# A gated cross-attention and mixture-of-experts layer on one core: earlier loads on another queue, idle products at the start, and two batches' norms in a later stage

## The chip, the cores and the metric

The kernel runs on one core of a Trainium2 chip. The metric is the device time of one execution in microseconds. The engines are TensorE (PE; its weight loads are listed as PEld), VectorE (DVE), ScalarE (ACT), GpSimd (POOL) and SyncE (SP). SP computes nothing: it issues transfers, in order. ACT and POOL issue some too.

## The reference, cut to what matters

The input is x (8 batches of 512 tokens, 256 channels), a context (8 × 1601 × 128), two gates and the weights.

```python
y = attention(layernorm(x)) : 16 heads of 16 channels
    softmax(q k^T / 4, causal) v  +  softmax(qc kc^T / 4) vc      # kc, vc from the context
x = x + tanh(g_xattn) * (y @ Wp + bp)
xf = layernorm(x).reshape(4096, 256)
for j in range(2):
    residual = xf
    gate = xf @ router_W[j] + router_b[j]
    _, ids = top_k(gate + gate_bias[j], 2)                        # 2 of 6 experts
    weights = softmax(where(selected, gate, -inf))
    h  = xf @ exp_Wup + exp_bup                                   # each expert
    h  = silu(h @ exp_Wg + exp_bg) * h
    eo = h @ exp_Wdown + exp_bdown
    s  = the same with 2 shared experts, summed
    y  = residual + sum(weights * eo) + s
    xf = y * rsqrt(mean(y * y) + 1e-6) * norm_w[j]
x = x + tanh(g_ffn) * xf
```

## The kernel before

A program runs four stages one behind the other, each in its own block with a barrier behind it: projections, attention, mix, experts. fp32 products are made of three products of split operands: each value is a high part (written by ACT) and a low part (by DVE), and `mm3` (lines 96 to 100) does high by low, low by high, high by high.

**Projections** (`stage_project`, lines 223 to 531). A loop over 8 batches. For each batch DVE takes the statistics, POOL their power −0.5 (line 353, `power`), DVE normalises (394), PE transposes (524), ACT and DVE split, PE makes query, key and value products into six PSUM banks, and ACT or DVE take them out with their bias. DVE writes the values into one buffer, `vbuf` (438). DVE also writes the low part of the context (404), ACT its high part (479). SP, in the order of the batch, loads the next context, stores query rows and key rows (314, 317), loads x two batches ahead (321), and stores `vbuf` (334); DVE may write `vbuf` again once that store has landed.

Attention works on items, and item 0 needs rows of batch 0 only. They are read back from DRAM into `f_kraw` and `f_qraw` by an object of the class `First`: `load_zeros` (207) issues 2 transfers, `load_rows` (212 and 216) issues one of 264 KB and two of 64 KB for each half h and each of three copies r, each onto 16 partitions. In the kernel before, ACT issues them among its bias work in batches 5 (h = 0) and 6 (h = 1). POOL then splits them into high and low parts (114, 116) once all eight powers are done.

**Attention** takes the span from 193 to 1558 us. The change does not touch it.

**Mix** (`stage_mix`, lines 1148 to 1545). One list of events, written out in Python, sets the order on every engine: each engine goes through the list and does its share of each event. In step s: A transposes attention's output of batch s and F fuses weights; FC combines; X applies the norm to batch s−2; O makes the output product of batch s−1 and adds the residual (DVE, 1349); FB makes a bias; N takes statistics (1357, 1361, 1363) and XN the rest of the norm of batch s−1 (POOL's power 1302, DVE 1381); T transposes and splits batch s−2; G makes router logits of batch s−3 or s−2 (1037). BC builds bias rows: BC(0) is VectorE's combination (1387, 1391) and a PE transposition (1540), BC(1) three pairs of DVE row corrections (1399, 1401). RO, RT and RP are the small steps of top-2 choice and ranks of half the batches; SC are indirect scatters by POOL (1056). There are eleven steps; the last three hold no O.

**Experts** (`stage_experts`, lines 1548 to 2122). Again one event list. It begins with the shared experts on the first half of the tokens: T transposes a tile of 512 tokens (2044), U are up products and gates, AC activations, S down products. Between them stand the router steps of the second half of the batches: `mixed(long, short, every)` puts one event of the short list behind each `every`-th of the long one. POOL's scatters are mixed in, one behind every third event, and wait for a count of finished activations (`pace`). Tiles take two buffers, `pslot`, in turn; products rotate through seven PSUM banks. Routed work (XTR, UP, ATR) follows.

## Time and profile before

| what | value |
|---|---|
| median of 3 runs (lowest to highest) | 2443.44 us (2441.26 to 2445.21) |
| profiled execution, its own time | 2445.26 us |
| its span, granted clock | 2443.5 us, 0.971 |
| PE busy, share of the span | 2328.6 us, 95% |
| DVE | 1847.4 us, 76% |
| ACT | 1557.1 us, 64% |
| POOL | 1081.3 us, 44% |

The page gives the span in 40 slices of 61 us; each digit is a share in tenths. The first three slices are the projections, slices 26 and 27 hold the mix, and the experts follow.

```profile
## 2 busy tenths in 40 slices
PE   7997999999999999999999999899999989999896
...
DVE  6757999999999999999999997475435645554647
ACT  3331888888888888888888888643444424433442
POOL 0225756464747464646565651124224153232414
PEclk9996999999999999999999999988999999999998
DMA  6898565545464546454545430652344223322623
```

PE is the engine with little idle time in nearly every slice. In a timeline row the first two numbers are start and duration in us (the ends of pipelined PE instructions are modelled), `xN` counts neighbours taken together, and the bracket has the idle time of the engine before it and what released it.

### The profile page before, as it was taken

The page shows a single profiled execution, that of the slowest core. Times are in us where ns is not written, and L with a number is a line of the kernel's source. Part 1 is how long each engine was busy: PE and PEld are TensorE (multiplying, and loading weights), DVE is VectorE, ACT ScalarE, POOL GpSimd, SP SyncE. Part 2 cuts the span into 40 slices and gives each one's busy share as a digit, 9 for nine tenths or more (in the row PEclk, how much of TensorE's full clock was granted, in tenths as well). Part 3 has the DMA queues.
Part 4 walks back from the last instruction along what each step waited for, and adds up shares of the span by engine and source line. Part 5 has one row for each costly group of instructions (what it writes and reads, how often), then busy time and mean ns, then how long its engine had stood idle before and what let it go on. Part 6 is the DMA issues. An engine that isn't in the chain of part 4 may idle for free. (4 is left out here: it accounts for less than half of the span.)

```text
span 2443.5 us, 55819 instructions
## 1 busy us (share of the span) xinstructions
PE 2328.6 (95%) x20454; PEld 1491.9 (61%) x20454; DVE 1847.4 (76%) x3107; ACT 1557.1 (64%) x3328; POOL 1081.3 (44%) x663
## 2 busy tenths in 40 slices
PE   7997999999999999999999999899999989999896
PEld 7983444444444444444444444587888878877785
DVE  6757999999999999999999997475435645554647
ACT  3331888888888888888888888643444424433442
POOL 0225756464747464646565651124224153232414
PEclk9996999999999999999999999988999999999998
DMA  6898565545464546454545430652344223322623
GB/s 245 331 313 159 100 100 81 90 78 90 76 91 75 90 80 88 82 86 84 86 84 84 86 60 13 194 174 82 100 128 136 80 83 104 92 69 81 186 83 110
DMA packets 172466, 272.01 MB, mean 111 GB/s; under 512 B 48276, under 2 KB 115064, under 8 KB 170808
## 3 DMA queue, kind: packets, MB, share of 16 engines
q1 hardware_dynamic: 158856, 231.81, 42.5%
q0 software_dynamic: 12288, 33.57, 4.5%
q10 hardware_dynamic: 1072, 3.23, 0.6%
q8 instruction: 165, 2.70, 0.5%
q14 instruction: 85, 0.70, 0.1%
HBM read 165.20 MB, written 101.98 MB: 109 GB/s over the span
## 5 line engine op out<-in xcount | busy, mean ns | idle before, releaser
L867 ACT ACTIVATE at_P<-at_ST 128x512 f32<-128x512 f32 (+4 forms) x2176 | 1091.8, 558 | 234.9 <-PE at_ST L910 189.9
L820 DVE TENSOR_REDUCE f_part<-at_R 128x2 f32<-128x804 f32 x1024 | 952.9, 989 | 46.7 <-PE at_R L898 29.4
L925 PE MATMUL at_OP<-at_P,at_V 128*32 128x256 f32 x8192 | 622.2, 384 | 3.6 <-ACT at_O L875 0.8
L910 PE MATMUL at_ST<-at_Q,at_K 64*128 64x512 f32 (+4 forms) x1428 | 324.5, 428 | 1.2 <-ACT at_P L867 0.9
L925 PEld LDWEIGHTS at_OP<-at_P,at_V 128*32 128x32 f32 x8192 | 172.9, 108 | 249.2 <-ACT at_P L867 183.8
L808 POOL TENSOR_SCALAR_AFFINE_SELECT at_P<-at_P 128x512 f32<-128x512 f32 x128 | 81.6, 637 | 496.5 <-ACT at_P L867 496.5
L898 PE MATMUL at_R<-at_K,at_Q 64*128 64x402 f32 x1344 | 272.4, 401 | 2.1 <-POOL at_Q L116 2.1
L910 PEld LDWEIGHTS at_ST<-at_Q,at_K 64*128 64x128 f32 (+1 forms) x1428 | 155.0, 181 | 127.3 <-ACT at_P L867 114.0
L1849 POOL DMA_INDIRECT ex_gb<-expert_rows,c_IDX x128 | 127.1, 993 | 235.3 <-DVE ex_ab L1906 139.1
L817 DVE TENSOR_REDUCE f_mx<-at_R 128x2 f32<-128x256 f32 (+3 forms) x256 | 204.4, 820 | 34.8 <-PE at_R L891 29.2
L1056 POOL DMA_INDIRECT sorted<-c_XR,c_IDX x128 | 127.9, 999 | 225.4 <-DVE c_bcmp L1132 87.3
L1906 DVE TENSOR_TENSOR ex_ab<-ex_bank,ex_sg 128x256 f32<-128x256 f32 x148 | 62.8, 424 | 214.3 <-ACT ex_sg L1989 178.0
L898 PEld LDWEIGHTS at_R<-at_K,at_Q 64*128 64x128 f32 x1344 | 126.0, 184 | 143.2 <-DVE f_part L820 106.3
L116 POOL TENSOR_TENSOR at_K<-f_kraw,at_K 128x4226 fp32r<-128x4226 f32 x21 | 194.1, 9244 | 1.8
L1989 ACT ACTIVATE ex_sg<-ex_bank 128x256 f32<-128x256 f32 x148 | 56.9, 384 | 182.5 <-PE ex_bank L100 170.9
L910 PE MATMUL at_ST<-f_Q,f_K 64*128 64x512 f32 (+4 forms) x748 | 170.4, 430 | 0.5 <-ACT at_P L867 0.5
L898 PE MATMUL at_R<-f_K,f_Q 64*128 64x402 f32 x704 | 150.3, 423 | 9.1 <-DVE f_part L820 7.4
L98 PE MATMUL ex_bank<-c_WH,ex_xbL 128*128 x296 | 143.9, 486 | 0.0
L98 PE MATMUL ex_bank<-ex_xH,c_WL 128*128 128x512 f32 x256 | 108.0, 422 | 17.8 <-DVE ex_xL L1863 16.1
L898 PEld LDWEIGHTS at_R<-f_K,f_Q 64*128 64x128 f32 x704 | 68.4, 191 | 88.0 <-DVE f_part L820 70.9
L910 PEld LDWEIGHTS at_ST<-f_Q,f_K 64*128 64x128 f32 (+1 forms) x748 | 80.9, 183 | 64.6 <-ACT at_P L867 61.0
L100 PE MATMUL ex_bank<-c_WH,ex_xbH 128*128 x296 | 117.8, 398 | 0.0
(252 smaller groups left out, 4544.7 us busy)
## 6 DMA issues: line engine op xcount, KB each, us to landing
f_kraw<-k_rows SPq DMA_DIRECT2D x372, 88.0 KB, 5.3
f_qraw<-q_rows SPq DMA_DIRECT2D x372, 64.0 KB, 2.8
expert_rows<-ex_rb SPq DMA_DIRECT2D x148, 128.0 KB
ex_xb<-sorted SPq DMA_DIRECT2D x72, 256.0 KB
v_items<-pj_vbuf SPq DMA_DIRECT2D x8, 2176.0 KB, 8.0
f_kraw<-k_rows SPq DMA_DIRECT2D x186, 88.1 KB, 5.7
k_rows<-pj_kpart SPq DMA_DIRECT2D x16, 800.5 KB, 4.3
sorted<-f_zero SPq DMA_DIRECT2D x74, 128.0 KB, 3.9
```

The costliest lines, as they stand in the source:

```text
L98: pe.matmul(out, wL, xH, start=start, stop=False)
L100: return pe.matmul(out, wH, xH, start=False, stop=stop)
L116: pool.tensor_tensor(out, raw, out.bitcast(F32), ALU.subtract).then_inc(s_lo, 1)
L808: pool.affine_select(out=diag, in_=diag, compare_op=ALU.is_ge, fill=0.0, base=0, pattern=[[0, G], [1, P]], channel_multiplier=-1).then_inc ...
L817: dve.tensor_reduce(maxima(SELF)[:, :, p, q], buf[:, :, 0:(q + 1) * P], AX.X, ALU.max).then_inc(s_drain, 1)
L820: dve.tensor_reduce(part[:, :, p, q, c], buf[:, :, 0:XC], AX.X, ALU.max).then_inc(s_drain, 1)
L867: act.activation(Pt[(NKT * n + s) % NP][0:rows, h, c0:T], ST[(NST * n + s * G + h) % NB][0:rows, c0:T], ACT.Exp, scale=SCALE).then_inc(s_e ...
L898: ins = pe.matmul(buf[:, h, 0:XC], Q[u][r0:r0 + 64, CROSS, p, q * P:(q + 1) * P], K[u][r0:r0 + 64, p, at:at + XC], start=True, stop=True)
L910: pe.matmul(ST[t % NB][0:rows, c0:T], K[n % NU][half, p, keys], Q[n % NU][half, kind, p, c0:T], start=True, stop=True).then_inc(s_st, 1)
L925: ins = pe.matmul(OP[32 * h:32 * h + 2 * D, at], V[n % 2][0:rows, key_tile(s), h, :], Pt[(NKT * n + s) % NP][0:rows, h, at], start=s in (0 ...
L1056: pool.indirect_dma_start(XS[h], bass.IndirectOffsetOnAxis(ap=self.IDX[h][:, j, t:t + 1], axis=0), XR[:, h * self.HT + t, :], None).then_i ...
L1849: pool.indirect_dma_start(gb[n % NGB][j][:, :], None, RS[h], bass.IndirectOffsetOnAxis(ap=R.IDX[h][:, j, t:t + 1], axis=0)).then_inc(s_ga[ ...
```

## The change

Four edits are made together.

- Projections, item 0: ACT issues none of item 0's transfers. SP issues all 20 (2 of zeros, 6 of keys, 12 of queries) in a row between batch 2 and batch 3. POOL splits item 0 once batch 5 is normalised and the rows have landed, and does the powers of batches 6 and 7 behind that.
- Projections, start: PE waits for the identity and makes 22 products of it with itself, in fp32, into the last PSUM bank, which is written over later, before the transpositions of batch 0.
- Mix: nine steps instead of eleven. N, XN, X, T and G are done for batches 0 to 5 only. The outputs of batches 6 and 7 are written straight to the resident tile `XR`. BC(0) stands in step 7 between O(6) and FB(7); BC(1) and the scatters of tiles 2 to 5 are gone from the mix.
- Experts: N, XN and X of batches 6 and 7 and the three row corrections stand among the first events; POOL's two powers lie between its scatters. Logits of batches 6 and 7 are made there, ahead of the second half's router steps: their tiles are transposed behind those of batches 0 and 1, into the slot of their parity. The router steps then follow two to an event, and 28 scatters instead of 20 one behind every second event. The semaphores of the norm and the raw rows belong to the router object, so that both stages count on; one spare semaphore serves all engines.

The beginning of the experts' list becomes: T00 T01 N6 U000 XN6 X6 N7 T10 U010 XN7 X7 BC0 AC00 U001 BC1 T11 U011 BC2 AC01 T40 T41 U100 G4 ... T50 T51 U200 G5, where the first digit counts passes: T40 and T41 are the two halves of batch 6's tile (pass 4), and G4 makes its logits; T50, T51 and G5 are batch 7's.

The diff, cut:

```diff
-                with sp.Fori(0, B - 2) as b:
+                with sp.Fori(0, 3) as b:
+                    body(b, True, True)
+                first.load_zeros(sp)
+                for r in range(3):
+                    for h in range(2):
+                        first.load_rows(sp, h, r, QS, KS)
+                with sp.Fori(3, B - 2) as b:
...
-                for n in range(4, B):
+                for n in range(4, 6):
                     power(n)
-                pool.wait_ge(s_xn, QT * B + 1)
+                pool.wait_ge(s_xn, QT * 6 + 1)
                 pool.wait_ge(first.s_ld, 16 * 6)
                 first.split_keys(pool, first.K, 0)
                 pool.wait_ge(first.s_qld, 16 * 14)
                 first.split_queries(pool, first.Q, 0)
+                for n in range(6, B):
+                    power(n)
...
-                        if early == 0 and rank[k] == 0:
-                            first.load_zeros(act)
-                        if early is not None and rank[k] in (0, 3, 6):
-                            first.load_rows(act, early, rank[k] // 3, QS, KS)
...
-                with act.Fori(0, B - 3) as b:
+                with act.Fori(0, B - 1) as b:
                     body(b, True)
-                body(B - 3, True, 0)
-                body(B - 2, True, 1)
...
+                pe.wait_ge(const.s_m, 2)
+                for _ in range(22):
+                    pe.matmul(acc[NBANK - 1][:, 0:P], idf[:, :], idf[:, :], start=True, stop=True)
                 transpose_x(0)
...
-        self.HB, self.HT, self.MSC = B // 2, B * QT // 2, 6
+        self.HB, self.HT, self.MSC, self.MB = B // 2, B * QT // 2, 2, B - 2
...
+        def x1_of(b):
+            return x1[b % 2][:, :, :] if b < R.MB else XR[:, QT * b:QT * (b + 1), :]
+
         events = []
-        for s in range(B + 3):
+        for s in range(B + 1):
             ev = [("A", s), ("F", s)] if s < B else []
             ev += [("RT", 0)] if s == R.HB + 3 else []
             late = len(ev)
             ev += [("FC", s)] if s < B else []
-            ev += [("X", s - 2)] if 0 <= s - 2 < B else []
+            ev += [("X", s - 2)] if 0 <= s - 2 < R.MB else []
             ev += [("O", s - 1)] if 0 <= s - 1 < B else []
+            ev += [("BC", 0)] if s == B - 1 else []
             ev += [("FB", s)] if s < B else []
-            ev += [("N", s - 1)] if 0 <= s - 1 < B else []
-            ev += [("G", s - 3)] if 0 <= s - 3 < B and s != R.HB + 2 else []
-            ev += [("BC", 0)] if s == B + 1 else []
-            ev += [("T", s - 2)] if 0 <= s - 2 < B else []
+            ev += [("N", s - 1)] if 0 <= s - 1 < R.MB else []
+            ev += [("G", s - 3)] if 0 <= s - 3 < R.MB and s != R.HB + 2 else []
+            ev += [("T", s - 2)] if 0 <= s - 2 < R.MB else []
             ev += [("G", s - 2)] if s == R.HB + 1 else []
-            ev += [("BC", 1)] if s == B + 1 else []
-            ev += [("XN", s - 1)] if 0 <= s - 1 < B else []
+            ev += [("XN", s - 1)] if 0 <= s - 1 < R.MB else []
             steps = []
             if s == R.HB + 2:
                 steps = [("RO", 0, i) for i in range(R.NRO)]
                 late = 1
             elif s == R.HB + 3:
                 steps = R.place(0)
-            elif s == R.HB + 4:
-                steps = [("SC", 0, t) for t in range(2, R.MSC)]
-                late = ev.index(("N", s - 1)) + 1
             share = -(-len(steps) // max(len(ev) - late + 1, 1))
             for i, e in enumerate(ev):
                 events.append(e)
...
                     events += steps[:share]
                     steps = steps[share:]
             events += steps
-            events += [("SC", 0, t) for t in range(2)] if s == R.HB + 3 else []
+            events += [("SC", 0, t) for t in range(R.MSC)] if s == R.HB + 3 else []
...
-                        dve.wait_ge(s_bo, NX)
+                        dve.wait_ge(s_bo, NE)
...
-        ev = [("RO", 1, i) for i in range(NRO)]
-        ev.append(("RT", 1))
+        rank1 = [("RO", 1, i) for i in range(NRO)] + [("RT", 1)] + R.place(1)
         dense, sums = shared_events(0)
-        shared = mixed(dense, ev + R.place(1), 1)
+        split, routed_late = [], {}
+        for e in dense:
+            q = e[1] + 1
+            if e[0] == "U" and e[2:] == (0, 0) and e[1] in (1, 2):
+                g = router_events(1, q)
+                routed_late[g[2][1]] = q % 2
+                split += g[0:2] + [e, g[2]]
+            else:
+                split.append(e)
+            if e == ("T", 0, 1):
+                split += [("N", B - 2)]
+            elif e == ("U", 0, 0, 0):
+                split += [("XN", B - 2), ("X", B - 2), ("N", B - 1)]
+            elif e[0] == "U" and e[1] == 0:
+                split += [("XN", B - 1), ("X", B - 1)] if e[2:] == (1, 0) else []
+                split += [("BC", 2 * e[3] + e[2] - 1)]
+        cut = split.index(g[2]) + 1
+        shared = split[:cut] + mixed(rank1, split[cut:], 2)
         last = ("AC", sums[0][1], 1)
         shared.remove(last)
         at(-2, 3, last)
         at(0, 2, *sums)
-        events += mixed(shared, [("SC", 0, t, j) for t in range(R.MSC, HT) for j in range(2)], 3)
+        events += mixed(shared, [("SC", 0, t, j) for t in range(R.MSC, HT) for j in range(2)], 2)
...
+        pslot = {pid: i % 2 for i, pid in enumerate(p for p in porder if p not in routed_late)}
+        pslot.update(routed_late)
+        pbefore = {pid: next((p for p in reversed(porder[:i]) if pslot[p] == pslot[pid]), None) for i, pid in enumerate(porder)}
...
+                    if e[0] == "XN":
+                        u = e[1] - R.MB
+                        pool.wait_ge(s_var, e[1] + 1)
+                        pool.tensor_tensor(rstd[u][:, :], var[u][:, :], expo[:, :], ALU.pow).then_inc(s_rstd, 1)
...
+                    elif e[0] == "N":
+                        b, u = e[1], e[1] - R.MB
+                        for t in range(QT):
+                            dve.bn_stats(st6[:, t, :], XR[:, QT * b + t, :]).then_inc(s_st, 1)
+                        dve.wait_ge(s_st, QT * (b + 1))
+                        r_.carrier(dve)
+                        if u:
+                            dve.wait_ge(s_nm, b)
+                        for t in range(QT):
+                            dve.bn_aggr(st2[:, t, :], st6[:, t, :]).then_inc(s_ag, 1)
+                        dve.wait_ge(s_ag, QT * (b + 1))
+                        dve.tensor_scalar(var[u][:, :], st2[:, :, 1], LN_EPS, None, ALU.add).then_inc(s_var, 1)
+                    elif e[0] == "XN":
+                        u = e[1] - R.MB
+                        dve.wait_ge(s_rstd, e[1] + 1)
+                        dve.scalar_tensor_tensor(nmr[u][:, :], st2[:, :, 0], -1.0, rstd[u][:, :], ALU.mult, ALU.mult
+                                                 ).then_inc(s_nm, 1)
+                    elif e[0] == "BC":
+                        h = (1, 2, 2)[e[1]]
+                        rows = slice(32 * h, 32 * h + 32)
+                        whole = R.raw[rows, :, :].rearrange("p r c -> p (r c)")
+                        dve.wait_ge(s_br, 2 * e[1] + 1)
+                        dve.tensor_tensor(whole, whole, BR[rows, :], ALU.subtract).then_inc(s_br, 1)
+                        dve.wait_ge(s_br, 2 * e[1] + 2)
+                        dve.tensor_copy(BR[rows, :], whole).then_inc(s_br, 1)
...
+                    elif e[0] == "X":
+                        b, u = e[1], e[1] - R.MB
+                        act.wait_ge(s_nm, b + 1)
+                        for t in range(QT):
+                            act.activation(XR[:, QT * b + t, :], XR[:, QT * b + t, :], ACT.Identity, bias=nmr[u][:, t:t + 1],
+                                           scale=rstd[u][:, t:t + 1]).then_inc(s_xf, 1)
...
+                        if pid in routed_late:
+                            pe.wait_ge(s_xf, QT * (tiles_of(pid) // QT + 1))
...
+                        if k == 0:
+                            pe.wait_ge(s_br, 7)
```

## Rows read from the trace of the kernel before

**Rows 1.** Windows: stretch, its length; PE, PEld, DVE, ACT, POOL busy; PEclk, DMA share, GB/s.

```profile
83.00:104.00 21.00, 21.00 (x133) 19.59 (x132) 15.12 (x38) 8.40 (x13) 1.78 (x3) 1.00 0.86 323
125.00:172.00 47.00, 42.82 (x258) 39.19 (x257) 28.31 (x75) 16.87 (x26) 3.81 (x3) 0.96 1.02 311
199.00:214.00 15.00, 11.72 (x34) 4.89 (x34) 15.00 (x18) 0.00 (x0) 2.99 (x3) 0.50 1.07 126
```

**Rows 2.** Timeline of SyncE's queue: start us, us, operation; stores of values.

```profile
80.81 0.38 SPq L334 DMA_DIRECT2D v_items<-pj_vbuf  x1
...
101.79 0.38 SPq L334 DMA_DIRECT2D v_items<-pj_vbuf  x1
...
192.20 0.39 SPq L334 DMA_DIRECT2D v_items<-pj_vbuf  x1
```

**Rows 3.** DMA issues, 0 to 240 us: count, KB each, us to landing.

```profile
v_items<-pj_vbuf SPq DMA_DIRECT2D x8, 2176.0 KB, 8.0
...
f_kraw<-k_rows ACTq DMA_DIRECT2D x6, 264.1 KB, 9.5
...
f_qraw<-q_rows ACTq DMA_DIRECT2D x12, 64.0 KB, 9.0
...
at_vraw<-v_items SPq DMA_DIRECT2D x1, 544.0 KB, 11.9
```

**Rows 4.** Projections: VectorE's timeline; line 404 (ns min/median/max); GpSimd's timeline.

```profile
110.49 0.76 DVE L438 TENSOR_TENSOR pj_vbuf<-pj_acc,pj_bvrow 128x256 f32<-128x256 f32 x2 [0.19 <-PE pj_acc L100]
...
L404 DVE TENSOR_TENSOR pj_ctxL<-pj_ctxr,pj_ctxH x8: 1828/1828/3761, 16.6 to 171.9; 128x1602 fp32r<-128x1602 f32 x8
...
170.21 3.81 POOL L114 TENSOR_SCALAR f_K<-f_kraw,f_low 128x4226 fp32r<-128x4226 f32 x1 [18.39 <-DMA f_kraw<-k_rows]
174.11 10.79 POOL L116 TENSOR_TENSOR f_K<-f_kraw,f_K 128x4226 fp32r<-128x4226 f32 x1
```

**Rows 5.** Start of the span: timeline of GpSimd and PE.

```profile
2.34 0.29 POOL L140 TENSOR_SCALAR_AFFINE_SELECT c_idf<-c_idf 128x128 f32<-128x128 f32 x1
...
10.92 1.97 PE L524 MATMUL pj_tps<-c_idf,pj_xn 128*128 128x128 f32 x8 [10.92 <-DVE pj_xn L394]
14.38 0.79 PE L98 MATMUL pj_acc<-pj_xH,pj_wL 128*128 128x512 f32 x1 [1.50 <-DVE pj_xL L400]
...
19.73 0.39 PE L99 MATMUL pj_acc<-pj_xL,pj_wH 128*128 128x512 f32 x1
```

**Rows 6.** Windows of the mix's end and of the experts' start (columns as in 1).

```profile
1645.00:1661.00 16.00, 10.61 (x52) 9.78 (x51) 9.71 (x26) 6.00 (x12) 11.23 (x11) 0.58 0.35 124
1655.50:1660.30 4.80, 3.58 (x16) 3.49 (x16) 4.54 (x7) 0.00 (x0) 2.82 (x3) 0.50 0.24 85
1670.00:1710.00 40.00, 40.00 (x222) 33.48 (x221) 26.52 (x66) 13.50 (x23) 20.03 (x19) 1.00 0.21 71
```

**Rows 7.** PE's timeline, mix's end and experts' start.

```profile
1633.37 1.05 PE L1499 MATMUL mx_tp<-c_bu,ea_wg 128*128 128x1 f32 x8 [0.38 <-DVE mx_yL L1331]
...
1661.21 1.94 PE L2044 MATMUL ex_bank<-c_idf,c_XR 128*128 128x128 f32 x8 [2.04 <-PEq L1218]
...
1681.05 0.60 PE L2044 MATMUL ex_bank<-c_idf,c_XR 128*128 128x128 f32 x4
...
1696.56 0.60 PE L2044 MATMUL ex_bank<-c_idf,c_XR 128*128 128x128 f32 x4
```

**Rows 8.** Timeline of VectorE and GpSimd there.

```profile
1636.40 1.41 DVE L1349 SCALAR_TENSOR_TENSOR mx_x<-mx_op,c_tg,c_XR 128x512 f32<-128x512 f32 x2
...
1638.78 1.40 DVE L1357 BATCH_NORM_STATS2 mx_st<-mx_x 128x6 f32<-128x256 f32 x4
...
1640.99 1.03 POOL L1302 TENSOR_TENSOR mx_rstd<-mx_var,mx_expo 128x4 f32<-128x4 f32 x1 [8.84 <-DVE mx_var L1363]
...
1676.28 0.69 DVE L1863 TENSOR_TENSOR ex_xL<-ex_bank,ex_xH 128x512 fp32r<-128x512 f32 x1
```

**Rows 9.** DMA issues, 1626 to 1661 us (columns as in 3).

```profile
x_blocks<-mx_x SPq DMA_DIRECT2D x3, 512.0 KB, 2.6
```

More of the change, by code:

```diff
@@ L57, in __init__ @@
     def __init__(self, nc, ctx, prefix):
-        self.nc, self.ctx, self.prefix, self.spare, self.sems = nc, ctx, prefix, {}, []
+        self.nc, self.ctx, self.prefix, self.sems = nc, ctx, prefix, []
     def sb(self, name, shape, dt=F32):
@@ L89, in carrier @@
     def carrier(self, eng):
-        if id(eng) not in self.spare:
-            self.spare[id(eng)] = self.sem(f"spare{len(self.spare)}")
-        eng.sem_inc(self.spare[id(eng)], 1)
+        eng.sem_inc(self.spare, 1)
 def mm3(pe, out, wH, wL, xH, xL, start, stop):
@@ L479, in ctx_high, with body @@
                     act.activation(ctxH[:, :], ctxr[:, :], ACT.Copy).then_inc(s_ctxH, 1)
-                def body(b, more, early=None):
+                def body(b, more):
                     seen = set()
@@ L1016, in __init__ @@
         self.WTS = [r_.sb(f"WTS{h}", [P, 2, HT]) for h in range(2)]
+        self.raw = r_.sb("raw", [96, 3, C])
+        self.norm_sems = [r_.sem(n) for n in ("st", "ag", "var", "rs", "nm", "xf", "br")]
         self.RB = r_.ps("RB", [P, T])
@@ L1177, in stage_mix @@
         s_so, s_xr = ([r_.sem(f"{n}{u}") for u in range(2)] for n in ("so", "xr"))
-        s_T, s_yH, s_yL, s_op, s_x1, s_st, s_ag, s_var, s_rs, s_nm, s_xf = (
-            r_.sem(n) for n in ("T", "yH", "yL", "op", "x1", "st", "ag", "var", "rs", "nm", "xf"))
+        s_T, s_yH, s_yL, s_op, s_x1 = (
+            r_.sem(n) for n in ("T", "yH", "yL", "op", "x1"))
+        s_st, s_ag, s_var, s_rs, s_nm, s_xf, s_br = R.norm_sems
         s_c, s_bi, s_fH, s_fL, s_cH, s_cL, s_bo = (r_.sem(n) for n in ("c", "bi", "fH", "fL", "cH", "cL", "bo"))
-        s_raw, s_rows, s_bc, s_br = (r_.sem(n) for n in ("raw", "rows", "bc", "br"))
+        s_raw, s_rows, s_bc = (r_.sem(n) for n in ("raw", "rows", "bc"))
         s_t, s_xH, s_xL = (r_.sem(n) for n in ("t", "xH", "xL"))
+        def x1_of(b):
+            return x1[b % 2][:, :, :] if b < R.MB else XR[:, QT * b:QT * (b + 1), :]
         events = []
-        for s in range(B + 3):
+        for s in range(B + 1):
             ev = [("A", s), ("F", s)] if s < B else []
@@ L1391, in _ @@
                                 dve.tensor_copy(bcx[:, m, row:row + NE], w["bc"][:, 0:NE, m]).then_inc(s_bc, 1)
-                    elif e == ("BC", 1):
-                        dve.wait_ge(s_br, 1)
-                        done = 1
-                        for n in range(1, 3):
-                            for h in range(n, 3):
-                                rows = slice(32 * h, 32 * h + 32)
-                                whole = raw[rows, :, :].rearrange("p r c -> p (r c)")
-                                dve.tensor_tensor(whole, whole, BR[rows, :], ALU.subtract).then_inc(s_br, 1)
-                                dve.wait_ge(s_br, done + 1)
-                                dve.tensor_copy(BR[rows, :], whole).then_inc(s_br, 1)
-                                done += 2
-                                dve.wait_ge(s_br, done)
                     elif e[0] == "RO":
@@ L1579, in stage_experts @@
         nw = r_.sb("nw", [P, NL, C])
+        st6 = sq[:, 0:6 * QT].rearrange("p (t n) -> p t n", t=QT)
+        st2 = sq[:, 6 * QT:8 * QT].rearrange("p (t n) -> p t n", t=QT)
+        var, rstd, nmr = ([sq[:, i * QT:(i + 1) * QT] for i in (n, n + 1)] for n in (8, 10, 12))
         expo = r_.sb("expo", [P, QT])
@@ L1754, in stage_experts @@
         porder = [e[1] for e in tno if e[2] == 0]
-        pslot = {pid: i % 2 for i, pid in enumerate(porder)}
-        pbefore = {pid: porder[i - 2] if i >= 2 else None for i, pid in enumerate(porder)}
+        pslot = {pid: i % 2 for i, pid in enumerate(p for p in porder if p not in routed_late)}
+        pslot.update(routed_late)
+        pbefore = {pid: next((p for p in reversed(porder[:i]) if pslot[p] == pslot[pid]), None) for i, pid in enumerate(porder)}
         cpass = [e[1] for e in acno if e[2] == 0]
@@ L1960, in _ @@
                         elif old is not None:
-                            act.wait_ge(s_G, B + gno["G", old] + 1)
+                            act.wait_ge(s_G, R.MB + gno["G", old] + 1)
                         act.activation(xH[pslot[pid]][:, c, :], banks[e][0][:, :], ACT.Copy).then_inc(s_xH, 1)
+                    elif e[0] == "X":
[4 more added lines that the diff above has]
+                                           scale=rstd[u][:, t:t + 1]).then_inc(s_xf, 1)
                     elif e[0] == "RP" and e[2] == 10:
@@ L2137, in build @@
         r_ = Res(nc, ctx, "c_")
+        Res.spare = r_.sem("spare")
         const = Constants(r_, a)
```

11 lines of the change are left out of this document (6 added, 5 removed).

## Prediction

> **What bounds the kernel now.** I read the share of the 40 slices first, then the windows of the three stretches that the change touches, then the timelines inside them. TensorE is busy for 95% of the span, so time is lost or won only where it waits or runs at its half clock. In a settled batch of the projections it has no idle time: 21.00 of 21.00 us at clock 1.00, with the DMA engines at 0.86 [rows 1]. In batches 5 and 6, where ScalarE issues item 0's rows, the DMA share is 1.02 and PE is busy 42.82 of 47 us [rows 1]. At the mix's end PE is busy 10.61 of 16 us at clock 0.58 [rows 6]; in the experts behind it 40.00 of 40 us at 1.00 [rows 6]. So the experts pass every us added there on to the end, while the mix's tail holds some 5 us idle and a half clock.
>
> **A. Item 0's rows, moved from ScalarE's queue to SyncE's.** Removed: the stores of values are issued one per batch, 101.79 − 80.81 = 20.98 us apart in batches 2 and 3, and the last stands at 192.20 [rows 2]. Four such periods from 101.79 would end at 185.71; the stretch that goes is 6.5 us.
> Added: 2 issues of zeros, 6 of keys and 12 of queries, 2 × 128 + 6 × 264.1 + 12 × 64 KB, 2.6 MB in 20 issues [rows 3], all behind the store of batch 2 at 80.81 and ahead of batch 3's stores and loads on SP. SP issues in order, so the next store of values waits behind them; VectorE may not write vbuf for batch 4, due at 110.49 [rows 4], until batch 3's store has landed. Between lie 29.7 us. In them the DMA engines have one period of ordinary traffic, 0.86 × 20.98 = 18.0, and a store of 2176 KB that they cannot put off: at 323/0.86 = 375 GB/s, 5.9 us. Spare: 29.7 − 24.0 = 5.7 us.
> What do the loads take? Below: in the 47 us beside ScalarE's loads the engines were busy 47 × 1.02 = 47.9 us, and 40.5 us of ordinary work at 0.86 is 34.8, so 13.1. Above: 126 GB/s in the stretch where only such 16-partition loads and a load of values run, at a share of 1.07 [rows 1], which for 2.67 million bytes is 21.2. I take 13.1, the same bytes beside the same stores, and keep 21.2 for the range. Stall: 13.1 − 5.7 = 7.4, at most 15.5. After such a pause PE's first products run at half clock, as they do after the idle start (0.79 against 0.39 us, [rows 5]): 1 us more, an estimate. GpSimd now splits item 0 ahead of the power of batch 6: its two instructions on keys alone are 3.81 + 10.79 us [rows 4], queries follow, and the power that normalise waits for stands behind all; nearly a whole period, so 0 to 3 us late, I take 1. New cost 9.4, old 6.5: **+2.9 us** (−0.5 to +13). Below −0.5 it goes only if the loads hide altogether, −6.5. Item 0's split cost nothing at the start of attention before, as it ran beside batch 7; none is gained there.
> On SP's queue the loads lie in front of the next batch's transfers; on ScalarE's they lay beside them. The Trainium skill, "DMA: Bandwidth & Descriptors", section "Queues, rings and completion order", says that each DMA engine takes one queue's descriptors in their order and turns between queues. The row of attention's load of values, 11.9 us to landing for 544 KB behind such loads on that queue, where stores of four times its size take 8.0 [rows 3], agrees. By the rule the upper price would hold.
> VectorE's low part of the context took 3761 instead of 1828 ns in the one batch where the split ran beside it [rows 4]. That is 1.9 us off PE's path. The skill's "SBUF — State Buffer", section "Who interferes with whom", says that a VectorE operation with two inputs in SBUF and a GpSimd operation that reads SBUF shut each other out for a whole instruction; by that the wait could be up to the 10.79 us of the split, where the trace has 1.9.
>
> **B. 22 idle products ahead of batch 0.** PE idles until 10.92 [rows 5]. The identity is written by 2.63 [rows 5], so the products lie in time that nothing uses. A product of 512 columns starts every 0.43 us there, so 22 would end by 2.63 + 9.4 = 12.0 even at that price, 1.1 late; at half of it, as for narrower ones, 5 us before the transpositions. If the clock is up from 10.92 on, the 8 transpositions (1.97) and the 13 products from 14.38 to 19.73 (5.35) take nearly half: −0.8 and −2.2, **−3.0**. If it falls again in the gaps (1.50 us idle ahead of 14.38), nothing is won. I take **−1.8**, nearer the full gain since the gaps are short (−3.0 to +1.1).
>
> **C. Last two batches' norm and router in the experts.** *The mix's end.* Removed: norms, transpositions and logits of batches 6 and 7, scatters 2 to 5 and three row corrections (7 VectorE instructions, 4.54 us, [rows 6]). New is a wait: PE's transposition of the bias rows now stands between the output of batch 6 and the bias of batch 7, and it waits for VectorE, which is behind: its sums of batch 6 (1.41) begin at 1636.40 [rows 8], four us after PE has left that output (bias of batch 7 at 1633.37, [rows 7]). With the last rank steps ahead and the rows' 1.1 us, PE goes on at about 1639.4 instead of 1633.4: 6 us idle, then half clock for the bias, batch 4's logits, a transposition and batch 7's output: 8 to 12 us, ending 1647 to 1652. VectorE's sums, the store of batch 7 (2.6 us to landing, [rows 9]) and the barrier follow; the experts' first PE instruction comes at 1651.6 to 1656.7, against 1661.21 [rows 7]: −4.5 to −9.6, I take −5.5, as PE has both the wait and the half clock.
> *The experts' start.* Measured from its first PE instruction. PE gets four more groups of 4 transpositions (batches 6 and 7, two halves), 4 × 0.35 = 1.4 (my estimate of what four take from start to start; their row, pipelined ends included, has 0.60, [rows 7]), and 2 × 1.8 of logits at full clock (3.58 at half, [rows 6]): 5.0. VectorE gets, ahead of the low part of tile 1's second half (1676.28, 15.1 in, [rows 8]): two norms of 1.40 + 0.7 [rows 8], the wait for GpSimd's power (1.03, [rows 8]), which is queued behind a scatter that is itself paced by the first activation, 2.4; two nmr of 0.2, two corrections of 1.57: 4.2 + 2.4 + 0.4 + 3.1 = 10.1. VectorE is idle a third of the time there (13.5 of 40 us, [rows 6]), so I let a third of it, 3.4, vanish in gaps, and the low part comes at 15.1 + 6.7 = 21.8. PE gets there at 18.1, my estimate: 15.1 and the 3 us of products that stand between in the new order. It waits **3.7**. The next wait is the second low part of batch 6's tile, ahead of batch 6's logits, 5.7 later at 27.5 (a correction of 1.57 and six low parts of 0.69, [rows 8]); PE would be there at 19.84 (1681.05, where tile 2's transpositions stand before) + 3.7 + 0.7 = 24.2: **3.3**. Half clock after two waits: 0.5. Sum 5.0 + 3.7 + 3.3 + 0.5 = +12.5 at the transpositions of tile 3 (35.35 in before, [rows 7]). Without VectorE's waits only 5.0 would be left. Rank steps go two to an event and scatters one per two; GpSimd is busy 20.03 of 40 [rows 6], so I cost them at nothing, and at 1 us if VectorE has no room.
> C: −5.5 + 12.5 = **+7** (−4.6 to +9).
>
> **Sum.** 2.9 − 1.8 + 7 = +8.1 on the profiled execution's 2445.26 (span 2443.5 and 1.8 around it), 2453.4; the median is 1.8 lower, 2443.44, so I say **2451**.
>
> **Rivals.**
> 1. *Faster: VectorE's new work in the experts is hidden and the mix's tail goes.* It is busy only 26.52 of 40 us there [rows 6], and the tail wastes most. If PE's wait for the bias rows is under 1 us and tile 1's low part is ready by 18.1, the tail is worth −9.6 − 5, the experts cost 5.0, C = −9.6; with A at −0.4 and B at −2: 2443.4 − 12 = 2431. Against it: VectorE's 10.1 us come all in the first 22 us, one behind another.
> 2. *No measurable change.* The loads fit into the spare of the DMA engines over two batches (A = −6.5) while C costs 7 and B gives 1.8: 2442.
> 3. *Slower still: the loads run alone.* By the in-order price, stall 15.5, A = +11; C +7, B −1.8: 2460. It decides where the loads take over 18 us.
> 4. *The warm-up does not hold.* B = 0, the rest as forecast: 2453.
>
> **How the numbers follow.** Forecast (with rival 4, which lies within it) 0.43, rival 1 0.27, rival 2 0.18, rival 3 0.12. The likeliest case's own range, with A's and C's smaller errors, is 2445 to 2457. The range reaches from near rival 1 to beyond rival 3: 2433 to 2462. A measurement here can tell 0.2% (4.9 us) from no change. Slower by over that, past 2448.3: most of the forecast and all of rival 3, 0.53. Faster, under 2438.6: rival 1, a part of rival 2, 0.28. Same: 0.19.
>
> **What would show it.** A: stores of values 20.98 apart in all batches but one, near batch 4, where one gap is about 28 to 29; if all are 21, rival 2. B: the first products 0.23 apart from 14.4. C: PE's gap at the bias rows near 1633 (6 us forecast), the experts' first transposition 5.5 earlier relative to the mix, and tile 3's transpositions 47.9 us behind it instead of 35.35; under 41, rival 1 stands. The forecast is wrong if VectorE's low part of tile 1 never holds PE, or if the tail before the experts shrinks by over 10 us.

## The result and the profile after

The changed kernel takes 2457.56 us (median of 10, 2453.36 to 2464.11), the kernel before 2439.85 (median of 10, 2430.84 to 2445.21). The ratio is 1.0076 with a 95% interval of 1.0059 to 1.0093: 14 to 23 us slower. The profiled execution has a span of 2459.5 us, 16.0 over the one of before.

The page's busy times, and the slices of the two engines that matter most (columns as in the table before):

```profile
PE 2340.5 (95%) x20498; PEld 1504.9 (61%) x20498; DVE 1851.4 (75%) x3107; ACT 1556.5 (63%) x3328; POOL 1079.7 (44%) x663
...
PE   9897999999999999999999999888999989989996
...
PEclk9996999999999999999999999988999999989998
```

PE is busy 12 us longer for 44 more matmuls (each of the 22 products in fp32 counts as two), and its idle time has grown by 4 us. The slices are too coarse to say where. Five marks say it: the stores of values, the first product of batch 6's output (line 1507, before 1513), the experts' first transposition, and tile 3's transpositions. The code between marks that the change leaves alone takes nearly the same time in both profiles (0.7 us less in attention, 2.4 more in the mix up to batch 6's output); a mark's distance to the next is then worth more than the whole time, which scatters by some 5 us. The stores of the changed kernel, as in [rows 2]:

```profile
77.99 0.38 SPq L332 DMA_DIRECT2D v_items<-pj_vbuf  x1
...
108.76 0.70 SPq L332 DMA_DIRECT2D v_items<-pj_vbuf  x1
...
199.32 0.38 SPq L332 DMA_DIRECT2D v_items<-pj_vbuf  x1
```

Batch 2's store comes 2.82 us earlier than at 80.81: that is the idle products (before, and the seven runs below that have neither these products nor loads of item 0 by then, have it between 80.12 and 81.46). The last comes 7.12 us later than at 192.20: so moving item 0's loads has cost 9.94. The six stores from batch 2 on stand at 77.99, 108.76, 135.69, 158.43, 179.24 and 199.32; the gaps behind the first two are 30.77 and 26.93 instead of 20.98, and what ScalarE's loads cost in batches 5 and 6 is gone.

What the engines and the DMA engines did from batch 2's store to batch 4's (timeline of SP, ACT, DVE and PE; windows with the columns of [rows 1]):

```profile
93.93 0.36 SPq L325 DMA_DIRECT2D pj_ctxr<-in_ctxT  x1
...
96.50 11.98 SPq L315 DMA_DIRECT2D k_rows<-pj_kpart  x4
```

```profile
110.18 1.54 ACT L485 ACTIVATE pj_ctxH<-pj_ctxr 128x1602 fp32r<-128x1602 f32 x1 [16.14 <-DMA pj_ctxr<-in_ctxT]
```

```profile
125.22 1.42 DVE L444 TENSOR_TENSOR pj_vbuf<-pj_acc,pj_bvrow 128x256 f32<-128x256 f32 x4 [5.63 <-issue]
```

```profile
114.30 0.58 PE L96 MATMUL pj_acc<-pj_wH,pj_xL 128*128 128x256 f32 x1 [8.09 <-DVE pj_qpart L430]
...
126.02 0.45 PE L96 MATMUL pj_acc<-pj_ctxH,pj_cL 128*128 128x402 f32 x1 [2.78 <-DVE pj_vbuf L444]
```

```profile
78.00:99.00 21.00, 21.00 (x132) 19.57 (x132) 15.10 (x37) 7.49 (x13) 3.69 (x6) 1.00 1.00 194
99.00:125.00 26.00, 16.16 (x76) 14.14 (x74) 7.64 (x18) 6.15 (x9) 6.24 (x3) 0.80 1.03 312
...
88.00:108.40 20.40, 18.21 (x108) 16.45 (x106) 6.70 (x17) 5.46 (x10) 0.00 (x0) 1.00 1.05 126
```

SP comes to the next context, batch 4's, only at 93.93, behind 20 issues that took it from 78.85 to 93.5; that load lands 16 us later, and ScalarE, then VectorE, then PE (8.09 us) wait for it. Four stores of key rows then hold SP for another 12 us, so that the store of batch 3's values is issued only at 108.76 and lands 16.4 us later; VectorE may not write batch 4's values before that, and PE waits 2.78 us for VectorE. The DMA engines are at 1.00 all the while but move 194 GB/s where a settled batch moves 323, and 126 in the 20.4 us from 88.00 on: the rate of the upper price in the prediction.

The mix's end and the experts, PE's timeline; these answer to [rows 7]:

```profile
1638.21 0.27 PE L1507 MATMUL mx_op<-mx_bpart,mx_part 96*128 96x256 bf16 x1
...
1647.74 0.66 PE L1534 MATMUL mx_comb<-c_idf,mx_bcx 128*96 128x128 f32 x2 [6.02 <-DVE mx_bcx L1397]
...
1662.97 1.86 PE L2096 MATMUL ex_bank<-c_idf,c_XR 128*128 128x128 f32 x8 [2.24 <-PEq L1224]
...
1685.10 0.50 PE L96 MATMUL ex_bank<-ex_xH,c_WL 128*128 128x512 f32 x1 [3.46 <-DVE ex_xL L1882]
1690.63 0.38 PE L1043 MATMUL c_RB<-c_rw,ex_xL 128*128 128x12 f32 x1 [2.46 <-DVE ex_xL L1882]
...
1713.75 0.66 PE L2096 MATMUL ex_bank<-c_idf,c_XR 128*128 128x128 f32 x4
```

From batch 6's output to the experts' start it is 1662.97 − 1638.21 = 24.76 us, where it was 1661.21 − 1629.48 = 31.73 (1629.48 is the same product in the trace of before): 7.0 saved, in spite of a wait of 6.02 at the bias rows. From there to tile 3 it is 50.78, where it was 35.35: 15.4 lost, 5.9 of them in two waits for VectorE's low parts. Why these are late stands on VectorE and GpSimd:

```profile
1674.11 0.16 DVE L1899 SCALAR_TENSOR_TENSOR ex_sq<-ex_sq 128x4 f32<-128x4 f32 x1 [2.36 <-POOL ex_sq L1853]
...
1684.35 0.69 DVE L1882 TENSOR_TENSOR ex_xL<-ex_bank,ex_xH 128x512 fp32r<-128x512 f32 x1
```

```profile
1672.03 0.96 POOL L1062 DMA_INDIRECT sorted<-c_XR,c_IDX  x1 [7.46 <-DVE ex_af L1921]
1673.01 1.07 POOL L1853 TENSOR_TENSOR ex_sq<-ex_sq,ex_expo 128x4 f32<-128x4 f32 x1
```

GpSimd's power of batch 6 stands behind a scatter that waits for the first activation, and VectorE waits 2.36 us for the power. The low part of tile 1 comes 21.4 us behind the experts' first transposition, 15.1 before.

Sum of the marks: −2.8 + 9.9 − 7.0 + 15.4 = +15.5, against 16.0 in the spans. What the marks leave out nearly cancels in this pair of profiles: attention −0.7, the mix up to batch 6's output +2.4, from tile 3 to the end −1.2.

### The profile page after: what moved, and what is told of

Same layout as the page of the kernel before. It is cut to its first block and busy times, and to the rows that moved or that the text cites. A ratio compares the mean times of both kernels' runs of the same rounds, so it can differ in the third digit from the quotient of the medians.

```text
span 2459.5 us, 55934 instructions
## 1 busy us (share of the span) xinstructions
PE 2340.5 (95%) x20498; PEld 1504.9 (61%) x20498; DVE 1851.4 (75%) x3107; ACT 1556.5 (63%) x3328; POOL 1079.7 (44%) x663
```

## The experiments

**One part at a time.** a_only is the kernel before with the loads on SP and the early split, b_only with the 22 products alone, c_only with the mix and experts of the change. a_act34 keeps ScalarE's loads, two batches earlier, with the early split:

```diff
-                with act.Fori(0, B - 3) as b:
+                with act.Fori(0, 3) as b:
                     body(b, True)
-                body(B - 3, True, 0)
-                body(B - 2, True, 1)
+                body(3, True, 0)
+                body(4, True, 1)
+                with act.Fori(5, B - 1) as b:
+                    body(b, True)
```

> The kernel before with edit A alone: item 0's 20 loads on SyncE's queue behind batch 2, GpSimd's split ahead of the powers of batches 6 and 7. Theory (the loads, in one queue, hold up the next batches' transfers): the last store of values comes 9.9 us later than before (7.1 later in the changed kernel plus the 2.8 that the idle products gave), so about 1.0041 of the time before. Rival (the loss of the projections is an effect of all edits together): under 1.002.

Measured: ratio 1.0073 (1.0056 to 1.0089), last store of values at 201.31, 9.1 later than before; from batch 2's store to the last it is 121.19 us, where it was 111.39: 9.8 more, the theory had 9.9. So the loss of the projections belongs to edit A alone. The whole time rose by more than the marks say (17 us against 9, while the profiled execution is 5.6 longer); what is behind the projections is the same code there, and this difference I can't place.

> The kernel before with the 22 idle products alone. Theory: the clock is up from the transpositions on and batch 2's store of values comes 2.8 us earlier, 78.0 against 80.8; the time falls by 2.8 us, 0.9989 of before. Rival (the gain is taken back where ScalarE's loads collide in batches 5 and 6, as the transfers set the pace there): last store of values at 192.2 as before, ratio 1.000.

Measured: 1.0012 (0.9995 to 1.0029). Batch 2's store at 79.49, the last at 190.74: 1.3 and 1.5 earlier, half of what I expected, and no gain that the whole time shows. The reason stands in PE's rows:

```profile
2.68 7.18 PE L573 MATMUL pj_acc<-c_idf 128*128 128x128 f32 x44 [2.68 <-POOL c_idf L140]
10.99 1.09 PE L524 MATMUL pj_tps<-c_idf,pj_xn 128*128 128x128 f32 x8 [1.13 <-DVE pj_xn L394]
13.80 0.79 PE L98 MATMUL pj_acc<-pj_xH,pj_wL 128*128 128x512 f32 x1 [1.72 <-DVE pj_xL L400]
```

The transpositions ran at the upper clock (1.09 us, [rows 5] has 1.97), but after 1.72 us of idling the first product took 0.79, the price of the lower level, and products stayed at it until about 17. In the changed kernel's own trace the product behind the same gap took 0.49 and the next ones 0.40. Whether the clock outlasts the gap differs from execution to execution: of the four profiles with idle products it did in two (the changed kernel, 0.49, and best, below, 0.50) and did not in two (this one, 0.79, and spread3_warm, below, 0.61).

> The kernel before with the mix and experts of the changed kernel, projections as before. Theory: the first transposition of the experts comes 7 us earlier in relation to batch 6's output, tile 3's transpositions 15 us later in relation to that, net 8 to 10 us slower, 1.0037. Rival (the loss in the experts is caused by a drift brought along from the projections): within 3 us of before.

Measured: 1.0033 (1.0018 to 1.0049). First transposition of the experts 1653.67, batch 6's first output product 1628.93: 24.74 us. Tile 3's transpositions 47.77 behind it, 12.4 more than before (and not 15): net +5.4 at that mark. The loss in the experts is the change's own. The further 3 us in the changed kernel come after 1680: there the products behind the wait of 3.46 us ran at the upper level (0.50 us the first), and PE then waited 2.46 us for the low part ahead of the logits; in c_only, behind a wait of 3.45, they ran at the lower level (0.79), and the second wait does not occur.

> The kernel before, with ScalarE's loads of item 0 kept on ScalarE's queue in their old pattern, but two batches earlier (batches 3 and 4), and GpSimd's split after batch 5 as in the change. Theory (SyncE's queue with its order is what makes the loads dear): stretch of the projections 6.5 us as before, last store of values near 192, ratio 1.000. Rival (moving the loads and the split into mid-projections costs by itself, whichever queue): last store of values near 202, ratio 1.004.

Measured: 1.0067 (1.0045 to 1.0089), last store at 204.73, even later than the rival said. Of the rival's two causes it is mostly the split: the gaps are 22.73 and 23.96 in the batches of the loads, 36.78 in the next. GpSimd's split waited for the rows, and the power of batch 6 behind it (timeline of GpSimd):

```profile
126.96 3.83 POOL L114 TENSOR_SCALAR f_K<-f_kraw,f_low 128x4226 fp32r<-128x4226 f32 x1 [17.40 <-DMA f_kraw<-k_rows]
130.87 10.63 POOL L116 TENSOR_TENSOR f_K<-f_kraw,f_K 128x4226 fp32r<-128x4226 f32 x1
141.60 1.97 POOL L114 TENSOR_SCALAR f_Q<-f_qraw,f_low 128x2048 fp32r<-128x2048 f32 x1
143.66 4.51 POOL L116 TENSOR_TENSOR f_Q<-f_qraw,f_Q 128x2048 fp32r<-128x2048 f32 x1
148.24 1.02 POOL L353 TENSOR_TENSOR pj_rstd<-pj_var,pj_expo 128x4 f32<-128x4 f32 x1
```

So this run does not tell the queue from the place; two more do, with the split behind all powers again.

**Queue or place.** a_sp_late is a_only, a_act34_late is a_act34, each with

```diff
-                for n in range(4, 6):
+                for n in range(4, B):
                     power(n)
-                pool.wait_ge(s_xn, QT * 6 + 1)
+                pool.wait_ge(s_xn, QT * B + 1)
...
-                for n in range(6, B):
-                    power(n)
```

> Edit A alone with its loads on SyncE's queue behind batch 2, but GpSimd's split of item 0 behind all eight powers as in the kernel before. Theory (the 20 loads hold up what stands behind them in SyncE's queue): the gaps between the stores of values of batches 2, 3 and 4 stay at about 30.6 and 25 to 28 us instead of 20.98, last store of values at 198 to 201, ratio 1.005. Rival (GpSimd's split in front of the powers makes half the loss): gap of batch 4 near 21, last store at 194 to 195, ratio 1.002.

Measured: 1.0044 (1.0028 to 1.006). Gaps 30.87 and 26.83, last store 201.07: the split in front of the powers is not what costs most. From batch 2's store to the last it is 119.61 us, 1.6 less than in a_only.

> ScalarE's loads on ScalarE's queue in batches 3 and 4, GpSimd's split behind all eight powers as in the kernel before. The run with the split after batch 5 lost 1.8 and 3.0 us in those two batches and 15.8 in the next, where the power of batch 6 stood behind a split that began late. Theory (loads beside the ordinary traffic are cheap, the queued power was the rest): stretch 4.5 to 6.5 us, last store near 191 to 192, ratio 1.000. Rival (loads in mid-projections cost more than at their end, on any queue): last store past 196, ratio over 1.002.

Measured: 1.0013 (0.9995 to 1.0032). Gaps 22.54 and 28.31, last store 194.02: a stretch of 8.9 us in the two batches, more than the 6.5 that I expected and less than SP's 15.7; the last store lies between theory and rival. PE waits there for VectorE's values alone (1.19 and 5.46 us); in a_sp_late it waits 8.19 us behind the late context and 3.06 for the values. So the wait for the context is what SP's queue adds. The windows of the two kernels over the same 43 us (columns as before; first SP's queue, then ScalarE's):

```profile
82.00:104.00 22.00, 22.00 (x137) 20.43 (x136) 15.10 (x37) 6.96 (x13) 3.38 (x4) 1.00 1.03 194
104.00:125.00 21.00, 12.81 (x63) 11.29 (x62) 7.64 (x18) 4.01 (x6) 1.01 (x1) 0.76 1.02 306
```

```profile
82.00:104.00 22.00, 20.81 (x130) 19.01 (x129) 14.86 (x37) 7.84 (x13) 3.17 (x4) 1.00 1.03 281
104.00:125.00 21.00, 15.54 (x84) 13.99 (x83) 10.35 (x24) 5.79 (x11) 1.01 (x1) 0.86 1.03 329
```

By this estimate the same bytes take the DMA engines 44.1 − (43 − 15.7) × 0.86 = 20.6 us by SP and 44.3 − (43 − 8.9) × 0.86 = 15.0 by ScalarE. The first is the upper price of the prediction (21.2), the second lies near its lower one (13.1). The windows end before the last loads have landed; over the three whole batches from batch 2's store to batch 5's the engines are busy 21.0 and 15.7 us longer than before. ScalarE's pattern also spreads the loads over two batches, and this pair does not part that from the queue; the same loads in small pieces on SP's queue were not tried.

**Loads spread over the batches.** spread has ScalarE issue one sixth in each of batches 2 to 5 and two in batch 6 (the fills are made two batches earlier):

```diff
-                body(B - 3, True, 0)
-                body(B - 2, True, 1)
+                for i in range(5):
+                    body(2 + i, True, (i,) if i < 4 else (4, 5))
```

> The kernel before with ScalarE's loads of item 0 spread over batches 2 to 6, one sixth in each of batches 2 to 5 and two in batch 6; the fills that they need are made after batch 1. Theory (the DMA engines have 2.9 us to spare in each batch, and a sixth of 13.1 us is 2.2): most of the 6.5 us goes, last store of values at 186 to 188, the time falls by 4 to 6 us if item 0's split, which then ends later than the projections, does not hold up attention; ratio 0.998. Rival (the loads cost a fixed stretch wherever they lie): last store at 192, ratio 1.000.

Measured: 0.9978 (0.9956 to 1.0). The stores stand 20.98 apart from batch 2 (itself 22.84 behind batch 1) to batch 5, batch 6's at 166.73; but the last at 193.99, 27.3 later. The ratio is the expected one, the mark is not: in this profile, the third slowest of ten executions, the last store comes 1.8 us later than before. So the gain of the whole time is not explained by it. In the last batch, VectorE and GpSimd:

```profile
167.63 10.75 DVE L404 TENSOR_TENSOR pj_ctxL<-pj_ctxr,pj_ctxH 128x1602 fp32r<-128x1602 f32 x1 [0.93 <-ACT pj_ctxH L479]
```

```profile
167.46 9.24 POOL L116 TENSOR_TENSOR f_K<-f_kraw,f_K 128x4226 fp32r<-128x4226 f32 x1
```

VectorE's low part starts 0.17 us behind GpSimd's product, takes as long as that lasts, and then its own 1.8.

**The split cut in two.** spread2 puts the keys behind the last power and the queries behind that low part; loads in batches 1 to 5:

```diff
                 for n in range(2, B):
                     power(n)
                 pool.wait_ge(first.s_ld, 16 * 6)
                 first.split_keys(pool, first.K, 0)
+                pool.wait_ge(s_ctxL, B + 1)
                 pool.wait_ge(first.s_qld, 16 * 14)
                 first.split_queries(pool, first.Q, 0)
```

> The kernel before with ScalarE's loads spread over batches 1 to 5 (one sixth each, two in batch 5), and GpSimd's split of item 0 in two: keys behind the last power, queries only when VectorE has made the low part of batch 7's context. In the run spread that low part took 10.75 us instead of 1.83 beside the split of the keys, and batch 7's store came 27.3 us behind batch 6's. Theory (VectorE's two-input operation was shut out for the whole of GpSimd's 9.2 us operation): the low part of batch 7 takes 1.8 us, every gap from batch 3 on is 20.98 or less, last store of values at 186 to 188, ratio 0.9975. Rival (the low part waited for the transfers, not for GpSimd): it stays over 5 us, last store at 192 or later.

Measured: 1.0048 (1.003 to 1.0066). The low part of the context took 1.8 us, as the theory says; but the split had begun 0.8 us ahead of VectorE's last normalise, and the last gap but one became 33.8. VectorE's normalise and GpSimd's split:

```profile
155.10 3.20 DVE L394 TENSOR_SCALAR pj_xn<-pj_xin,pj_st,pj_rstd 128x256 f32<-128x256 f32 x1
...
158.22 9.24 DVE L394 TENSOR_SCALAR pj_xn<-pj_xin,pj_st,pj_rstd 128x256 f32<-128x256 f32 x1
```

```profile
154.33 3.82 POOL L114 TENSOR_SCALAR f_K<-f_kraw,f_low 128x4226 fp32r<-128x4226 f32 x1
158.23 9.08 POOL L116 TENSOR_TENSOR f_K<-f_kraw,f_K 128x4226 fp32r<-128x4226 f32 x1
```

Each of the two normalise steps ends within 0.2 us of the GpSimd operation beside it. Such a step takes 0.4 us alone.

**BC(0) behind the output of batch 7.** c_bc8 is c_only with

```diff
-            ev += [("BC", 0)] if s == B - 1 else []
             ev += [("FB", s)] if s < B else []
...
             ev += [("G", s - 2)] if s == R.HB + 1 else []
+            ev += [("BC", 0)] if s == B else []
```

> The change's mix and experts alone, but with the combination of the bias rows, BC(0), behind the output of batch 7 and batch 5's logits instead of ahead of batch 7's bias. Theory (PE's 6 us wait for VectorE at BC(0), and the half clock behind it, are lost): PE's wait of 6 us is gone, batch 7's output ends 6 to 9 us earlier, the rows' own chain then ends the mix some 2 us later than the store, so 4 to 7 us faster than with BC(0) ahead: 0.9975 of the run c_only, 1.0008 of before. Rival (PE waits as long for VectorE at the next step, the bias of batch 7 or the output, since VectorE is late by that much anyway): under 2 us faster than c_only.

Measured by the marks: from batch 6's first output product (1633.41) to the experts' first transposition (1650.97) 17.6 us instead of 24.7, the 7 us of the theory; tile 3 at 65.6 from the same mark, 67.1 before, 72.5 in c_only. Measured by the whole time: 1.0032 (1.0012 to 1.0052), no better than c_only, though its interval would allow 5 us of the 7. How much of the gain reaches the end stays open: from tile 3 to the end the nine profiles with the experts of before differ by up to 11 us (735.5 in spread3_warm, 746.9 in before, mean 741.0). The three with the change's experts (the changed kernel, c_only and this run) take 744.1 to 746.1. As before's own profile is the longest of its nine, comparing it with one other hides some 4 us that the change seems to cost behind tile 3, where its rank steps and scatters now stand; with three profiles against nine this is not shown.

**Less for VectorE at the experts' start.** c_all is c_bc8 with the corrections at the fourth shared tile and the scatters behind the powers:

```diff
-                split += [("BC", 2 * e[3] + e[2] - 1)]
+            elif e[0] == "U" and e[1] == 3 and e[2:] != (0, 0):
+                split += [("BC", 2 * e[3] + e[2] - 1)]
...
-        events += mixed(shared, [("SC", 0, t, j) for t in range(R.MSC, HT) for j in range(2)], 2)
+        cut = shared.index(("X", B - 1)) + 1
+        events += shared[:cut] + mixed(shared[cut:], [("SC", 0, t, j) for t in range(R.MSC, HT) for j in range(2)], 2)
```

> The change's mix and experts alone with BC(0) behind batch 7's output, the three row corrections moved from the first shared tile to the fourth, and GpSimd's scatters kept behind the two powers. From batch 6's first output product to tile 3's second transpositions it is 75.9 us in the kernel before, 82.9 in c_only and 76.0 in c_bc8. Theory (VectorE's corrections and its wait for GpSimd's power made PE wait 3.5 and 2.5 us for low parts): the 3.46 us wait ahead of the products of tile 1's second half falls under 1 us and the stretch to 70 to 72; time 4 us under before, ratio 0.998. Rival (PE's own moved work of 5 us and the denser rank steps are what the experts lose): stretch 75 or more, ratio 1.000 or above.

Measured: 1.0033 (1.0014 to 1.0052). The stretch to tile 3's second transpositions fell to 1702.64 − 1630.39 = 72.3, 3.7 under before, and the wait of 3.46 is gone, so VectorE's corrections and its wait for the power, moved together here, were what PE waited for there. From tile 3 to the end it is 760.0, some 14 us more than in c_bc8. Two waits of that stand at the change to routed work (PE, timeline):

```profile
1717.53 0.58 PE L96 MATMUL ex_bank<-c_dH,ex_aL 128*128 128x256 f32 x1 [7.52 <-DVE ex_aL L1925]
1734.89 0.61 PE L2148 MATMUL ex_bank<-c_BR,c_SEL 96*128 96x512 bf16 x1 [4.17 <-DVE c_BR L1904]
```

The second wait is for the last correction: I had put it too late. The first follows an idle time of VectorE that ends 0.7 us behind the last of GpSimd's postponed scatters; that the scatters cause it is argued from this order, not shown.

> Both repairs and the idle products together: spread2's loads, 22 idle products, c_all's mix and experts. If the parts add: 5 to 6 us from the loads, 1 to 3 from the idle products, 4 to 6 from the mix and experts, 10 to 15 us under before, ratio 0.994 to 0.996. If the rest of the experts gives the gain back, as the whole times of c_bc8 and c_only were equal although their marks were 7 us apart: ratio 0.998.

Measured: 1.0087 (1.0067 to 1.0107): neither forecast. It has spread2's projections and c_all's experts together, and carries the faults of both: the last gap but one is 33.7, the last store stands at 196.97, and from tile 3 to the end it is 758.5.

**Loads spread, idle products, and the split behind the last normalise.** spread3_warm leaves mix and experts as before. It has the idle products, the loads of spread2, and GpSimd's split of the keys behind the last normalise:

```diff
                 for n in range(2, B):
                     power(n)
+                pool.wait_ge(s_xn, QT * B + 1)
                 pool.wait_ge(first.s_ld, 16 * 6)
                 first.split_keys(pool, first.K, 0)
                 pool.wait_ge(s_ctxL, B + 1)
```

> The kernel before, mix and experts untouched, with the 22 idle products and ScalarE's loads spread over batches 1 to 5; GpSimd splits the keys behind the last normalise and the queries behind the low part of batch 7's context. In the run spread2 the split of the keys began 0.8 us before VectorE's last normalise, which then took 13.0 us instead of 1.4 and emptied PE. Theory (VectorE and GpSimd shut each other out for whole instructions, so the split must lie between VectorE's operations that collide): normalise 1.4, the low part of batch 7 under 4 us, no gap of stores over 23 us, last store of values at 185 to 188; 4 to 7 us under before, ratio 0.997 to 0.9985. Rival (the split takes its time from PE wherever it lies): last store at 190 or later, ratio 1.000.

Measured: 0.9986 (0.9972 to 0.9999), 2436.22 us against 2440.22. The last store and the two engines beside each other:

```profile
185.56 0.39 SPq L334 DMA_DIRECT2D v_items<-pj_vbuf  x1
```

```profile
151.87 1.37 DVE L395 TENSOR_SCALAR pj_xn<-pj_xin,pj_st,pj_rstd 128x256 f32<-128x256 f32 x4
...
166.40 1.89 DVE L405 TENSOR_TENSOR pj_ctxL<-pj_ctxr,pj_ctxH 128x1602 fp32r<-128x1602 f32 x1 [0.93 <-ACT pj_ctxH L480]
```

```profile
153.35 3.82 POOL L114 TENSOR_SCALAR f_K<-f_kraw,f_low 128x4226 fp32r<-128x4226 f32 x1 [2.24 <-DVE pj_xn L395]
157.26 9.34 POOL L116 TENSOR_TENSOR f_K<-f_kraw,f_K 128x4226 fp32r<-128x4226 f32 x1
```

The split's first two operations lie between VectorE's normalise and its low part, overlapping the latter by 0.2 us, and the projections end 6.6 us earlier than before; the idle products alone gave 1.5 of that (b_only). The largest gap is 23.11, where I had expected none over 23. The whole time gains 3 to 4 us, less than the mark, with an interval that reaches nearly to no gain.

## Why the prediction was right, and where it was not

The direction held, by the sum of three parts of which one was badly sized. The measured 2457.56 lies outside the likeliest case's own range (2445 to 2457) and nearer to rival 3's 2460 than to the forecast's 2451: what came is rival 3, which I had given a chance of 0.12.

- **A, forecast +2.9, measured +9.9.** The term that failed is what the loads take: I took 13.1 us as the nearest row and kept 21.2 for rival 3; a_sp_late gives 20.6 to 21.0. With 20.6 the prediction's sum comes to +10.4. The row came from loads beside other traffic, on a queue of their own, and the change takes just that away. Rival 3, with the rule of the Trainium skill's "DMA: Bandwidth & Descriptors" beside it ("Queues, rings and completion order"), forecast +11 here. The path was only half right: I let PE wait for vbuf in batch 4, and it does, for 2.78 us; but ahead of that it waits 8.09 us for batch 4's context, whose load was held up behind SP's own 15 us of issuing and then in the queue, and that wait stands nowhere in the prediction. That the corrected sum meets 9.9 so closely is therefore in part luck. The late powers, forecast at 1 us, show no delay in the changed kernel (GpSimd waits for VectorE's variance ahead of the power of batch 6).
- **The collision of VectorE and GpSimd.** I wrote 1.9 us from the trace and, beside it, up to 10.79 by the Trainium skill's "SBUF — State Buffer", "Who interferes with whom". In the change it was 3.1 (4.92 against 1.83 in the low part of batch 5), and in that batch PE is busy only 21.47 of 22.74 us, so that a part of it does reach PE's path. In spread a low part waited out an instruction of 9.24 us to its end, and in spread2 a normalise step one of 9.08. The first is as the Trainium skill's section says.
- **B, forecast −1.8, measured −2.8 in this profile and −1.3 in b_only.** Rival 4, that the clock falls in the gap, is true of two of the four profiles with idle products.
- **C, forecast +7, measured +8.4 in the changed kernel, +5.4 in c_only.** The wait at the bias rows was forecast at 6 us and is 6.02; tile 1's wait 3.7 and 3.46; the logits' wait 3.3 and 2.46, in c_only none. Tile 3's distance was forecast at 47.9 and is 50.78, in c_only 47.77: that this comes so near is luck, as a lower clock stood there in the place of the second wait. The mix's end gave 7.0 instead of 5.5. The denser rank steps and scatters, costed at nothing, may cost some 4 us behind tile 3 (c_bc8, not shown).

The median rose by 17.7 us where I forecast 8: 7 of the difference are A's, 1.4 C's, and the idle products gained 1 more than forecast; the remaining 2 the marks do not place.

## What to carry to other kernels

A transfer's price is not in its bytes alone: the same loads took the DMA engines 21 us in one burst on the queue of everything else and 15 to 16 in two parts on a queue of their own, and spread in sixths on that queue they left the stores one period apart. Before a load is moved, list what stands behind it in the new queue, and take its time from a stretch where it runs alone. Work that is moved into a stage bound by one engine must fit the gaps of the engines that feed it at that point, and not on average: VectorE had a third of its time free there, and still held up PE twice. And in this kernel a long GpSimd operation on SBUF needs a place between VectorE's operations, to be found in the timeline; a wait that looks superfluous (GpSimd's wait for the last normalise) can be what keeps it there.

## What the runs showed of the hardware that I had not expected

A VectorE tensor-scalar operation of 128x256 with one SBUF tensor, 0.4 us alone, was held for 3.20 and 9.24 us beside two GpSimd operations (spread2): I had counted on that for operations with two SBUF inputs alone. And SP itself was held: 20 issues took it 15 us, with pairs of 64 KB taking from 0.79 to 3.45 us, while the transfers ahead had not all landed; four stores of key rows behind them held it for another 12.
